# Low halves of layer 0's projection weights made behind the first normalisation, and 14 and 5 idle products instead of 20 and 8

**Profiler page.** One profiled execution on the slowest core, in us unless ns is written; L12 is line 12 of the kernel. 1 busy time (PEld: TensorE's weight loads), 2 busy tenths in 40 slices (PEclk: granted clock), 3 DMA queues, 4 the chain that ended last, 5 costly groups with the idle time before them and its releaser, 6 DMA issues. The chain is left out here.

```text
span 203.4 us, 4557 instructions; the slowest of 8 cores (200.4 to 203.4 us)
## 1 busy us (share of the span) xinstructions
PE 187.0 (92%) x1775; PEld 109.5 (54%) x1775; DVE 147.1 (72%) x315; ACT 119.3 (59%) x201; POOL 92.1 (45%) x107
## 2 busy tenths in 40 slices
PE   7999999998899889899878889799999999999992
PEld 2444233336355452654664443477676677768881
DVE  0745788999999999986858479867668585663342
ACT  2234333975878586599520156575968778586550
POOL 8490211058527723965610401454547373565730
PEclk9997999999999999999999999999999999999998
DMA  4982998103110300200000680000000000000000
GB/s 150 174 325 50 155 266 204 58 3 100 31 55 21 90 23 0 58 23 2 19 3 0 174 342 3 0 0 5 0 3 3 2 3 0 3 0 3 3 0 26
DMA packets 11348, 12.11 MB, mean 60 GB/s; under 512 B 632, under 2 KB 9128, under 8 KB 11200
## 3 DMA queue, kind: packets, MB, share of 16 engines
q1 hardware_dynamic: 11184, 11.55, 21.0%
q10 hardware_dynamic: 144, 0.28, 0.4%
HBM read 11.66 MB, written 0.17 MB: 58 GB/s over the span
## 5 line engine op out<-in xcount | busy, mean ns | idle before, releaser
L1295 POOL TENSOR_TENSOR a_pl<-a_p,a_ph 128x1024 f16<-128x1024 f32 (+1 forms) x16 | 33.6, 2099 | 34.5 <-ACT a_ph L1288 34.5
L673 POOL TENSOR_TENSOR e_hid<-e_th,e_up 128x512 f32<-128x512 f32 x15 | 20.6, 1373 | 27.6 <-DVE e_th L665 17.6
L124 PE MATMUL bank<-idle 128*128 128x512 f16 x88 | 25.7, 427 | 2.2 <-POOL idle L1086 1.3
L1282 ACT ACTIVATE a_p<-bank 128x1024 f32<-128x1024 f32 x16 | 16.4, 1024 | 14.6 <-PE bank L1273 11.0
L531 ACT ACTIVATE a_pt<-bank 128x1024 f32<-128x1024 f32 (+2 forms) x24 | 21.1, 879 | 1.9 <-PE bank L518 1.7
L1230 DVE TENSOR_REDUCE a_mx<-bank 128x2 f16<-128x1024 f32 x16 | 19.6, 1226 | 1.0 <-PE bank L1219 0.3
L477 DVE TENSOR_REDUCE a_top<-bank 128x2 f16<-128x384 f32 (+2 forms) x24 | 19.0, 819 | 0.8 <-PE bank L450 0.5
L613 POOL TENSOR_TENSOR w_gul<-w_gu,w_guh 128x512 f16<-128x512 f32 x8 | 9.2, 1154 | 17.6 <-ACT w_guh L609 17.6
L700 PE MATMUL bank<-w_down,e_hid 128*128 128x128 f32 x128 | 16.4, 281 | 0.8 <-issue 0.8
L1288 ACT ACTIVATE a_ph<-a_p 128x1024 f16<-128x1024 f32 x16 | 16.9, 1056 | 0.3
L124 PEld LDWEIGHTS bank<-idle 128*128 128x128 f16 x88 | 9.2, 107 | 14.4 <-issue 6.6
(11 more groups left out here) (204 smaller groups left out, 481.7 us busy)
## 6 DMA issues: line engine op xcount, KB each, us to landing
han<-rb_scratch SPq DMA_DIRECT2D x3, 1024.0 KB, 13.0
w_gu<-in_gu SPq DMA_DIRECT2D x8, 256.0 KB, 7.3
w_e<-in_e SPq DMA_DIRECT2D x4, 512.0 KB, 8.0
w_late<-in_late SPq DMA_DIRECT2D x16, 96.0 KB, 2.0
w_down<-in_down SPq DMA_DIRECT2D x1, 1024.0 KB, 10.8
more<-in_more SPq DMA_DIRECT2D x1, 553.0 KB, 6.0
w_proj<-in_proj SPq DMA_DIRECT2D x1, 512.0 KB, 8.9
first<-in_first ACTq DMA_DIRECT2D x1, 269.5 KB, 4.5
```

The costliest lines, as they stand in the source:

```text
L124: nc.tensor.matmul(out, idle[:, 0:P], idle[:], start=True, stop=True)
L673: nc.gpsimd.tensor_tensor(hid[:, u % 4, :], th[:, u % 3, :], up[:, u % 3, :], ALU.mult).then_inc(s["hid_done"], 1)
L1282: nc.scalar.activation(p32[:, t % 2], st[:], ACT.Exp).then_inc(s["exp_done"], 1)
L1295: nc.gpsimd.tensor_tensor(pl[:, t % 2, some], p32[:, t % 2, some], ph[:, t % 2, some], ALU.subtract).then_inc(s["lo_ready"], 1)
```

**Timings so far.**

- median of 3 runs: 205.26 us (205.15 to 205.26)
- the profiled execution's own time: 205.22 us
- its span on the slowest core, core 7: 203.4 us
- spans of the eight cores: 200.4 to 203.4 us
- busy on core 7: PE 187.0, DVE 147.1, ACT 119.3, POOL 92.1 us

**Reference program.**

```python
x = L0_attn_x
xn = _layernorm(x, axis=-1)
s = _L0_attn_ref(xn, global_token, qkv_w, proj_w, proj_b)      # 16 heads of 8, block-causal
g = _silu(_L0_ffn_ref(xn, router_weight, ..., down_bias))       # 8 experts, 2 chosen
x = x + s * g
xn = _layernorm(x, axis=-1)
s = _L1_attn_ref(xn, w_qkv, w_out, rel_bias)                    # 16 heads of 64, relative bias
g = _silu(_L1_ffn_ref(xn, router_W, ..., eb2))                  # 15 experts, 3 chosen, 1 shared
x = x + s * g
```

**Modification.** DVE makes the low halves of the weights (L329, L331) behind the four xn instead of ahead of L919 and the xn. PE issues 14 idle products instead of 20 ahead of its wait for the variance and 5 instead of 8 behind it. Nothing else is touched; no operation is added or dropped but these nine idle products.

```diff
-BUSY = (20, 4, 9, 13, 2, 11)
+BUSY = (14, 4, 9, 13, 2, 11)
...
             keep_busy(nc, k["idle"], bank[:, 0, :], BUSY[0])
             loaded["const"](pe)
             pe.wait_ge(norm["var_ready"], 1)
-            keep_busy(nc, k["idle"], bank[:, 0, :], 8)
+            keep_busy(nc, k["idle"], bank[:, 0, :], 5)
             norm["tensor"](pe)
...
             nc.vector.tensor_copy(xh[:, 0:1], w["glob"]).then_inc(g["glob_ready"], 1)
-            proj["vector_weights"](dve)
             dve.wait_ge(g["glob_ready"], 1)
             nc.vector.tensor_tensor(xl[:, 0:1], w["glob"], xh[:, 0:1], ALU.subtract
                                     ).then_inc(g["glob_ready"], 1)
             norm["vector_norm"](dve)
+            proj["vector_weights"](dve)
             norm["vector_low"](dve)
```

**Estimate beforehand.** Slowest core's span = start of first L114 product + 190.0 + (0 or 1.45) us. The lowest sum with a fall, 201.65, plus 0.05 for DVE gave 201.7; plus 1.8 outside the span, 203.5 us; range 202.4 to 204.6.

**After the run.** Change in run time: -0.5%.

The changed kernel takes 204.0 us against 205.2 us (median of 20 runs each); the ratio is 0.995 with a 95% interval of 0.9929 to 0.9972. That is 1.2 us or 0.5% faster; 1.75 us were forecast.

The account below looks back on a forecast made before the run.

Parts of the forecast that it names:

- What bounds it: Behind its first L114 product every core needs 190.0 us, so a later or earlier start arrives whole at the end.
- rstd at 1.02: POOL's rstd (L168) in layer 0 drops from 1.65 to 1.02 us without DVE's two-input work beside it; gain 0.63 us.
- Rival 2: In layer 0 rstd stays at 1.65 us as first of its kind; only 0.99 counts, 204.3 us; chance 0.18.
- The low halves behind the norm: Moving wl and wvl behind the four xn delays the low half of x (L159) slightly; 0.05 us taken.
- The turn: With fewer idle products, ACT's copy starts 0.42 us behind the last xn on every core; core 7 regains 0.99 us.
- Starts of 10.20 to 10.70 on cores 0, 5 and 7: First L114 product at 10.70 on core 0, 10.20 on core 5, 10.38 on core 7.
- A fall of 0 or 1.45 us: Each core's span gains nothing, or 1.45 us if TensorE's granted clock falls once; three of eight cores fell before.
- 201.7 us for the slowest core: Slowest core's span: lowest of three sums with one clock fall, 201.65, plus 0.05 for DVE.
- The sum 0.99 + 0.63: Core 7's first L114 starts 1.62 us earlier: 0.99 from fewer idle products, 0.63 from the shorter rstd.
- Rival 1: No late core's clock falls; the slowest is core 0 at 200.7, 202.5 us; chance 0.20.
- Rival 3: The earlier start is swallowed by a load or POOL step that doesn't move; 205.2 us; chance 0.07.
- Rival 4: PE idles ahead of the variance and xn, so the clock falls in the turn; slower, 205.75 us; chance 0.05.

Follow-up runs that it names:

- x alone: Kernel before, with SyncE issuing the large loads behind x and the masks only when x has landed; 205.21 us, ratio 1.0003.
- the last experiment: Changed kernel with large loads held until x lands, and idle products added at layer 0's end and among the small products; 202.95 us, ratio 0.9889.

**Why the prediction was right, and where it was off.**

*What bounds it.* Right: behind the first L114 every core without a fall needs 190.0 to 190.2 us, in all profiles taken except where products were added among the small ones there.

*rstd at 1.02.* Right, 1.03; the cause was wl, as the run with wl left ahead shows. Rival 2 is out.

*The low halves behind the norm.* Right, and a little dear: 0.05 us was put in, none was seen. POOL's cast did wait (0.98 us), harmlessly.

*The turn.* Right on six cores, 0.41 to 0.43 behind xn, and not "on every core": on cores 0 and 3 the 19 products still hold it, by 0.16 and 0.07 us. They took 7.18 us on core 0 and 6.16 on core 6, where x came sooner and isn't held; the sum had gone by core 7's pace in one execution.

*Starts of 10.20 to 10.70 on cores 0, 5 and 7.* This step failed: the sums took each core's landing of x from one execution. Core 7's statistics began at 5.81 instead of 5.07 us, core 1's at 5.85 instead of 3.99; the starts on cores 0, 5 and 7 were 10.05, 9.46 and 11.12, and the latest of all, 11.16 on core 1, was half a microsecond later than the latest that I had. In the kernel before the landing of x set the start of one core of eight in the profile, with the change that of six.

*A fall of 0 or 1.45 us.* This term was mis-sized: there is a third value, 3.0 us in the profile, that was not in the list of cores before. By the mean clock of 0.983 it came in one of 93 executions with 28 idle products (the kernel before, with x alone or not, and the move alone), and in eight of 48 with 19 and nothing added among the small products; the execution at 206.2 us named above and one of the idle products alone at 206.3 us show it as well. So it goes with the fewer idle products or with the earlier starts that they allow, which no run separates. The move alone had none in 12.

*201.7 us for the slowest core.* Measured are 204.0 - 1.8 = 202.2. The forecast took the lowest of its three sums with a fall and gave no reason for it; that the highest of them, 202.2 for core 0, equals the measurement is luck, as in the profile core 0 was neither that late nor the slowest. An estimate from the 18 lists: with 1.45 us in place of 3.0 for each 0.983, the slowest core's median would be 201.95 instead of 202.15. So some 0.2 of the 0.5 us lie in the deeper loss; the rest is left to the later starts and to which core falls, and no run divides it further. The 2.3 us of the last experiment are not the size of this change: they contain an earlier x and the cure for the falls, at 0.65 us, and that cure was never put into the kernel before.

*The sum 0.99 + 0.63.* The order of size is right on the mean over the cores (0.75 and 0.47). That the second counts only with the first done is shown by the run with the move alone. On the slowest core the second could not be seen.

*The rivals.* Rival 1 (no late core falls) came true in three of 18 executions. Rival 3 is out. Rival 4 gave a pause of 0.85 us ahead of the variance on core 7, but no slow turn: the four idle products behind the turn took 1.03 us on every core of every profile, about 0.21 us apart, which is the upper level. (The pace is the better witness there: the profile's clock reads 1.00 from the start, even where the first idle products are 0.43 us apart.) What clock was lost went later, behind the small products and at the end of layer 0. The Trainium skill (TensorE: Matmul & The Clock Gate, "What's actually happening") treats the slow level as the default that activity lifts; the kernels with three products of 512 columns among the small ones agree, with no core of 72 below a mean clock of 0.994.

Left open: why the clock of some cores stays low for twice as long, and what beside the held-back loads delays x on half of the cores. Neither was tried.

**What to carry to other kernels.**

Where a wait is covered by filler work, look at both sides: shortening the chain brings nothing until the filler is cut, and once it is cut the next thing in the chain, here a load that lands at a different time on every core, sets the end. On a metric that takes the slowest of eight cores, read a start's spread and the falls of the clock over many executions before putting a number on it; and a step that costs every core a little can still pay there, if it takes away a rarer, larger loss. Two-input DVE work next to a short POOL operation on the critical path belongs behind it.

**What the runs showed of the hardware.**

A 128x4 operation on POOL took 1.03 us alone and 1.65 us beside a 0.95 us subtraction of two SBUF tensors on DVE; a cast of 0.19 us took 0.98. The Trainium skill (SBUF — State Buffer, "SBUF: two separate sides") has the exclusion, and all four numbers agree with it; that DVE's next two-input operations ran on time while POOL's was still under way (L331 in the earlier trace rows, L921 above) doesn't fit a lock held for POOL's whole instruction. Ahead of the last microseconds, TensorE's clock fell at two places, 5.3 to 5.7 us behind the first L114, behind a stretch of very small products in which PE shows as busy, and at the end of layer 0, about 90 us behind it. One fall cost about 1.45 us; at the first place it also came at 3.0 us. With three products of 512 columns among the small ones and nine at the end of layer 0 no core fell at either place in two profiles, and none of the 72 in nine executions has a mean clock below 0.994; the price was 0.65 us.
